# GpSimd takes the token numbers of the next expert block ahead of its waits for a block's values

## The diff under test

GpSimd takes the copy of the token numbers out of `scatter(b)` into a function of its own. It is called for block 0 ahead of the first scatter, and for block b+1 at the start of `scatter(b)`, ahead of the waits for the values of block b. The number of copies and scatters is the same.

```diff
-            def scatter(b, slot, rolled):
-                par = slot % 2
+            def take_numbers(b, slot):
                 pool.wait_ge(xg_in[slot], 4 * (b - slot) + 16)
                 if not isinstance(b, int) or b > 3:
-                    pool.wait_ge(added[par], 8 * (b - par) - 16)
+                    pool.wait_ge(added[slot % 2], 8 * (b - slot % 2) - 16)
                 pool.sem_inc(pool_held, 1)
                 pool.tensor_copy(idx_out[slot][:], xg[slot][:, D:D + 1]).then_inc(idx_out_done, 1)
+
+            def scatter(b, slot, rolled):
+
+                par = slot % 2
+                if not isinstance(b, int) or b < NBLOCK - 1:
+                    take_numbers(b + 1, (slot + 1) % 4)
                 landed = pool.value_load(others[0:1, bass.ds(b, 1)], min_val=16, max_val=8 * NBLOCK + 8) if rolled else None
                 pool.wait_ge(idx_out_done, b + 1)
                 pool.wait_ge(y_done, b + 1)
...
+            take_numbers(0, 0)
             for b in range(4):
                 scatter(b, b, False)
```

More of the change, by code:

```diff
@@ L1642, in _ @@
             pool.wait_ge(experts_known, 2)
+            def take_numbers(b, slot):
+                pool.wait_ge(xg_in[slot], 4 * (b - slot) + 16)
+                if not isinstance(b, int) or b > 3:
+                    pool.wait_ge(added[slot % 2], 8 * (b - slot % 2) - 16)
+                pool.sem_inc(pool_held, 1)
+                pool.tensor_copy(idx_out[slot][:], xg[slot][:, D:D + 1]).then_inc(idx_out_done, 1)
             def scatter(b, slot, rolled):
                 par = slot % 2
-                pool.wait_ge(xg_in[slot], 4 * (b - slot) + 16)
-                if not isinstance(b, int) or b > 3:
-                    pool.wait_ge(added[par], 8 * (b - par) - 16)
-                pool.sem_inc(pool_held, 1)
-                pool.tensor_copy(idx_out[slot][:], xg[slot][:, D:D + 1]).then_inc(idx_out_done, 1)
+                if not isinstance(b, int) or b < NBLOCK - 1:
+                    take_numbers(b + 1, (slot + 1) % 4)
                 landed = pool.value_load(others[0:1, bass.ds(b, 1)], min_val=16, max_val=8 * NBLOCK + 8) if rolled else None
```

## The program it belongs to

```python
logits = xf @ router_w.T
topk_vals, topk_idx = jax.lax.top_k(logits, 2)
topk_weights = jax.nn.softmax(topk_vals, axis=-1)
gate = jax.nn.silu(jnp.einsum('nd,edf->enf', xf, w1))
value = jnp.einsum('nd,edf->enf', xf, w2)
expert_out = jnp.einsum('enf,efd->end', gate * value, w3)
out = jnp.sum(expert_out[topk_idx, tok] * topk_weights[..., None], axis=1)
h = h + out
```

## Baseline

| | before |
|---|---|
| time, median of 3 runs (lowest to highest) | 1374.62 us (1373.54 to 1374.99) |
| the profiled execution: its own time / its span | 1372.92 us / 1371.2 us |
| granted TensorE clock, mean of the span | 0.98 |
| TensorE matmul busy | 1306.1 us (95%) |
| VectorE busy | 813.6 us (59%) |
| ScalarE busy | 777.4 us (57%) |
| GpSimd busy | 563.0 us (41%) |
| scatters of the last stage (L1661) | 71, from issue to landing 4.4 / 4.7 / 9.6 us (min / median / max) |

### Profiler output for the unedited kernel

How to read it: one execution, slowest core, us unless ns; L and a number is a source line. 1 busy time by engine, 2 the same in 40 slices (tenths; PEclk the granted TensorE clock), 3 DMA queues, 4 the chain that set the end, 5 groups by cost and what they waited for, 6 DMA issues and landing times. The chain is left out here.

```text
span 1371.2 us, 33146 instructions
## 1 busy us (share of the span) xinstructions
PE 1306.1 (95%) x10531; PEld 1033.4 (75%) x10532; DVE 813.6 (59%) x1722; ACT 777.4 (57%) x3019; POOL 563.0 (41%) x682
## 2 busy tenths in 40 slices
PE   6999999999999879999999999998489999999997
PEld 5998888988889758777777777776356766666665
DVE  5645555445555558888888888986534343343443
ACT  6767677676676648777777777776112222222221
POOL 2556554544545222324444444445523333333333
PEclk9999999999999989999999999998699999999999
DMA  7143333433223224434443333335896565555564
GB/s 286 43 163 128 124 115 106 131 107 115 92 99 100 90 66 152 153 135 146 162 175 125 138 123 131 131 109 169 293 312 113 103 102 101 105 100 102 107 99 79
DMA packets 82750, 179.25 MB, mean 131 GB/s; under 512 B 11296, under 2 KB 12832, under 8 KB 82080
## 3 DMA queue, kind: packets, MB, share of 16 engines
q1 hardware_dynamic: 49904, 98.87, 21.4%
q0 software_dynamic: 23152, 61.93, 19.3%
q10 hardware_dynamic: 9648, 17.88, 4.8%
HBM read 93.93 MB, written 89.49 MB: 134 GB/s over the span
## 5 line engine op out<-in xcount | busy, mean ns | idle before, releaser
L1661 POOL DMA_INDIRECT out<-d_y,d_idx_out x71 | 110.9, 1562 | 245.2 <-DMA out<-d_y,d_idx_out 168.3
L1071 ACT ACTIVATE b_probs<-ab_bank,b_neg_max 128x128 f32<-128x128 f32 x512 | 182.1, 402 | 31.0 <-DVE b_neg_max L1186 31.0
L266 ACT ACTIVATE a_probs<-ab_bank,a_neg_max 128x64 f32<-128x64 f32 x512 | 153.2, 414 | 76.5 <-DVE a_neg_max L363 76.5
L1784 PE MATMUL d_bank<-halves,d_xg_T_hi 128*128 x568 | 185.9, 408 | 2.3 <-DVE d_xg_T_lo L1720 2.3
L456 PE MATMUL ab_bank<-a_x_hi,wqkv_hi 128*128 128x256 f32 x512 | 144.6, 282 | 12.3 <-DVE wqkv_lo L315 9.8
L456 PE MATMUL ab_bank<-a_x_hi,wqkv_lo 128*128 128x256 f32 x512 | 144.3, 282 | 0.0
L456 PE MATMUL ab_bank<-a_x_lo,wqkv_hi 128*128 128x256 f32 x512 | 144.2, 282 | 0.0
L1724 DVE TENSOR_TENSOR d_hidden<-d_gate,d_bank 128x256 f32<-128x256 f32 x71 | 29.9, 421 | 189.6 <-ACT d_gate L1601 189.6
L266 ACT ACTIVATION_READ_ACCUMULATOR a_probs<-ab_bank,a_neg_max 128x1 f32 x512 | 139.6, 307 | 0.0
L1799 PE MATMUL d_bank<-weights_arena,d_hidden_T 128*128 x284 | 135.7, 601 | 3.7 <-ACT d_hidden_T L1605 3.7
L259 ACT ACTIVATE a_k_blk<-ab_bank,a_bqk_sb 32x256 f32<-32x256 f32 x256 | 119.5, 467 | 32.7 <-PE ab_bank L456 29.5
(11 more groups left out here) (242 smaller groups left out, 3450.2 us busy)
## 6 DMA issues: line engine op xcount, KB each, us to landing
r_xrows<-xs_dram ACTq DMA_DIRECT2D x67, 260.5 KB, 2.8
halves<-halves_dram SPq DMA_DIRECT2D x16, 1024.0 KB, 12.7
a_x_raw<-x_pairs SPq DMA_DIRECT2D x16, 512.0 KB, 4.1
weights_arena<-w POOLq DMA_DIRECT2D x32, 256.0 KB, 3.3
h_dram<-h_out SPq DMA_DIRECT2D x32, 256.0 KB, 2.0
next_h<-h_dram SPq DMA_DIRECT2D x32, 256.0 KB, 2.7
h1b_dram<-h1b_out SPq DMA_DIRECT2D x32, 256.0 KB, 4.1
halves_dram<-chunk_hi POOLq DMA_DIRECT2D x32, 256.0 KB, 2.3
```

Of the source, the lines that this page charges most:

```text
L266: last = nc.scalar.activation(probs[a][:, h, :], bank[2 * a + i][:, (h % 8) * SEG:(h % 8 + 1) * SEG], ACT.Exp, bias=neg_max[a][:, h:h + 1] ...
L1071: last = nc.scalar.activation(probs[:, g, j, :], bank[g][:, j * P:(j + 1) * P], ACT.Exp, bias=neg_max[:, h:h + 1], accum_out=sums[:, h:h + 1])
L1661: pool.indirect_dma_start(out_dram, bass.IndirectOffsetOnAxis(idx_out[slot][:, 0:1], 0), y[par][:], None, compute_op=ALU.add).then_inc(add ...
L1784: last = nc.tensor.matmul(bank[2 + par][:], x[:, kt], w, start=n == 0, stop=n == 3 * KT - 1)
```

## Timing with the edit

New time over old: 0.998, so close to no change.

| | before | after |
|---|---|---|
| time, median of 11 runs each (lowest to highest) | 1374.62 us (1373.54 to 1376.37) | 1371.80 us (1370.87 to 1373.72) |
| the profiled execution: its own time / its span | 1372.92 / 1371.2 us | 1371.72 / 1370.0 us |
| TensorE matmul busy | 1306.1 us | 1306.4 us |
| mean granted TensorE clock | 0.98 | 0.981 |
| scatters, issue to landing, min / median / max | 4.4 / 4.7 / 9.6 us | 4.4 / 4.7 / 8.5 us |

The ratio is 0.998, with a 95% interval of 0.9971 to 0.9989: the kernel became 2.8 us faster.

A forecast was written before the change was run, and what follows sets the result against it. TensorE was taken to bound the last stage at 5.17 us a block. The 5.6 us step shrinks to 3.9, less 0.3 is 3.6, or 5.4 if scatter 2 lands normally; likeliest net 3.8, giving 1370.8 us, range 1368.6 to 1373.8.

The forecast's parts named there:

- No gain from the steady blocks or the end: Last stage's 60-odd steady blocks and its last scatter: scatters start on VectorE's values there, so nothing was expected.
- The slow landings as the condition: Start of last stage: scatters 0 and 1 land slowly beside the expert weights, 9.57 us for scatter 1.
- ScalarE held by its own order: Start of last stage: ScalarE waits 9.20 us for block 3's copy, a load heading its order; TensorE waits 2.76 us.
- The first step of the sum: `up` of block 6, waiting only for VectorE, starts about 1020.3 where it was 1025.94: 5.6 us earlier.
- The second step: `up` of block 7 begins near 1027.6, not 1031.55, if scatter 2's landing stays: a gain of 3.9 us.
- scatter 3's landing: After `up` of block 7: takes another 0.3 us from the 3.9 us gain and leaves 3.6.
- The rival, that moved loads slow scatter 1 by up to 1 us: Start of last stage: two loads move beside scatter 1; strongest slower way, about 3 us, 1377.6 us; chance of slower 0.04.
- Scatter 2 in the usual 4.7 us: Start of last stage: scatter 2 lands in 4.7 us without block 7's load beside it, making the gain 5.4 us.

## Review

### Why the prediction was right, and where it was off

In this part, scatter b is the indirect DMA of block b, and where a time is said to be counted from block 0's `down`, that instruction's start in the same profile is taken off (995.78 us before, 997.20 after), because executions come into the last stage at different times.

**Main cause.** In the kernel before, ScalarE's load of a later block stood in its instruction order ahead of the hidden values that TensorE needed, and the load waited for GpSimd's copy, which stood behind a scatter that waited for the slow landing of the one before it (9.57 us). The change takes the copy out from behind that scatter: ScalarE's 9.20 us wait ahead of block 4's hidden values became 1.50 us, TensorE's 2.76 us wait for them is gone, and the kernel went from 1374.62 to 1371.80 us. With the early copy kept but ScalarE made to wait for one more copy, the gain was gone: 1374.72 us beside 1374.92 us of the kernel before. ScalarE then stood 9.16 us again, and TensorE 2.76.

**No gain from the steady blocks or the end: right.** The prediction put all of the gain at the start of the last stage. With the copy early for blocks 1 to 7 alone the kernel took 1371.82 us, the same as the full change.

**The slow landings as the condition: right.** The prediction saw the first scatters land slowly beside the expert weights. With these 8 MB loaded later, the kernel before took 1365.91 us and the changed one 1366.84 us: no gain from the early copy, and 8 to 9 us from the loads. In the profiles the stage from block 0's `down` to the last scatter took 370.42 us before, 367.77 after, and 362.36 and 362.32 with late loads. So of the 8.06 us that the loads at the start of the stage cost, the change gave back 2.65. Of the other 5.41, TensorE's 3.13 us wait for what scatter 2 holds up is the largest part, and no copy shortens that landing. The Trainium skill says in "DMA: Bandwidth & Descriptors", section "Issuing engines are not separate DMA queues", that transfers started from different engines run on the same 16 DMA engines and interleave. The runs fit that: beside SyncE's weight loads the first two scatters issued by GpSimd landed in 8.0 to 9.6 us in both kernels, and the median over the kernel is 4.7.

**ScalarE held by its own order: right.** The prediction took the load at the head of ScalarE's order as what kept the hidden values back. The Trainium skill, "PSUM — Partial Sum Buffer", section "Engine vs sequencer instructions", calls ScalarE's queue a strict FIFO. The rows agree: with ScalarE's load held, the load was issued at 1020.40 us and the hidden values, behind it in the order, were taken at 1020.78.

**The first step of the sum: too small, and its time met by luck.** `up` of block 6 was expected near 1020.3 us, 5.6 us earlier, and came at 1020.06. But this execution entered the stage 1.42 us later. Counted from block 0's `down`, `up` of block 6 came 7.3 us earlier (1025.94 - 995.78 = 30.16 before, 1020.06 - 997.20 = 22.86 after). The forecast left VectorE's release by scatter 1 where it was. That scatter started 0.38 us earlier and landed in 8.46 us instead of 9.57, so VectorE was free 1.5 us earlier, and TensorE was busy for 11.97 of the 12 us from 1008 to 1020.

**The second step: right.** `up` of block 7 was to be 3.9 us earlier than its old start, on the condition that scatter 2 landed when it had. The old start, in the timeline of the kernel before:

```profile
1031.55 0.71 PE L1784 MATMUL d_bank<-halves,d_xg_T_hi 128*128 x2
```

Counted from block 0's `down` it came 3.87 us earlier (1031.55 - 995.78 = 35.77 before, 1029.10 - 997.20 = 31.90 after). The condition nearly held: scatter 2 landed 29.6 us after that `down` before and 30.0 us after. This bound is why the larger first step gave nothing more.

**The size: 3.8 us were forecast, 2.8 measured.** The missed term is TensorE's clock behind the wait that stays. The sum took off 0.3 us for scatter 3's landing and put nothing for the clock, so 3.6 us remained, and it settled on 3.8 because scatter 2 might land in 4.7 us. But scatter 2 landed in 8.04 us; scatter 3's landing held up VectorE and not TensorE; and TensorE, which had stood 3.13 us, ran most of `up` of block 7 at half clock. Here are stretches of both kernels, with the busy time of each engine, the granted clock, the DMA share and GB/s. Before:

```profile
1022.00:1025.00 3.00, 2.92 (x4) 1.37 (x5) 1.34 (x4) 0.71 (x2) 0.00 (x0) 0.50 0.97 270
...
1028.00:1031.00 3.00, 3.00 (x15) 1.96 (x14) 0.91 (x2) 1.34 (x3) 1.84 (x3) 1.00 0.88 172
```

After:

```profile
1022.00:1025.00 3.00, 3.00 (x13) 1.72 (x11) 0.00 (x0) 0.97 (x2) 0.00 (x0) 1.00 1.07 357
...
1028.00:1031.00 3.00, 2.58 (x7) 1.81 (x8) 1.20 (x5) 0.37 (x1) 2.77 (x4) 0.56 0.40 66
```

The clock was 0.50 of full speed from 1022 to 1025 us before, and full there after; but after, it was 0.56 from 1028 to 1031 us, where before it was full. The stall was not removed as a whole: a shorter one came two blocks later, and the half clock came with it. From `up` of block 7 to `up` of block 8 it took 6.40 us (1035.50 - 1029.10) instead of the usual 5.17: 1.23 us. The 3.87 us less this is 2.64, and the whole stage gained 2.65. A single pair of executions does not fix this closely, and the interval of the measured gain, 1.5 to 4.0 us, holds the 3.8 too. With the copy early for blocks 1 to 7 alone, the same two starts were 6.73 us apart (1028.35 and 1035.08), a price of 1.56 us, and the stage took 367.00 us, 3.42 less than before. Of the clock itself, the Trainium skill's "TensorE: Matmul & The Clock Gate", section "Part 1: The HAM clock gate", gives 1.2 GHz as the level after idling and 2.4 GHz as that of sustained work. The trace agrees: the pair of transpositions that took 0.38 us at 1019.59 took 0.69 us behind the idle time, at 1028.42.

**The rival, that moved loads slow scatter 1 by up to 1 us: not seen.** ScalarE's loads of blocks 6 and 7, before:

```profile
1010.72 0.34 ACTq L1593 DMA_DIRECT2D r_xrows<-xs_dram  x1
...
1021.19 0.34 ACTq L1593 DMA_DIRECT2D r_xrows<-xs_dram  x1
```

and those of blocks 6 and 8 after, with that of block 7 between them at 1014.59:

```profile
1009.43 0.34 ACTq L1593 DMA_DIRECT2D r_xrows<-xs_dram  x1
...
1021.12 0.34 ACTq L1593 DMA_DIRECT2D r_xrows<-xs_dram  x1
```

The load of block 6 was beside scatter 1 in both kernels, and only that of block 7 was new there. Scatter 1 landed in 8.46 us instead of 9.57.

**Scatter 2 in the usual 4.7 us, because the load of block 7 is no longer beside it: wrong.** The load of block 8 took that place, 2.00 us after the scatter's start where the load of block 7 had stood 2.01 us after it, and scatter 2 took 8.04 us instead of 6.2. Two things may have made it slower, and no run separates them. It started earlier beside the weights, of which the last landed 28.4 us after block 0's `down` before and 32.4 us after. And executions differ: with ScalarE held, where scatter 2 and the loads stood as before, it took 7.4 us.

### What to carry to other kernels

A wait in an engine's instruction order holds everything behind it: where one engine's load waits for another engine's small copy, look at what that copy itself stands behind. Before reordering such a chain, ask why the chain is slow; here moving the loads of weights that are needed only later gave 8 to 9 us where the reordering gave 2.8, and left the reordering nothing to gain. And when a removed stall is followed by a shorter one, price TensorE's clock at the new place too: here that took 1.23 of the 3.87 us by which `up` of block 7 had come earlier.

### What the runs showed that was not expected

With the weights in flight and the copies early, scatters 0, 1 and 2 all landed in 7.5 us or more. Here is the chain of waits with early copies for blocks 1 to 7 alone, 1005 to 1040 us:

```profile
1001.17 7.96 DMA out<-d_y,d_idx_out
...
1010.08 7.49 DMA out<-d_y,d_idx_out
...
1018.47 7.93 DMA out<-d_y,d_idx_out
```

With early copies in all blocks they were 7.98, 8.46 and 8.04 us, and before 8.36, 9.57 and 6.2. Starting a scatter earlier need not make it land earlier: in the kernel after, scatter 2 started 1.48 us earlier than before, counted from block 0's `down`, and landed no earlier.

A slow landing among the steady blocks cost TensorE nothing. With the weights loaded later, in the order of the kernel before, scatters 7 and 8 landed in 9.5 and 6.4 us beside the first 2 MB, and TensorE was busy for all of the 18 us from 1032 to 1050. At the start of the stage each scatter waits for the landing of the one before, and with 8 MB in flight they started 8.93 and 9.37 us apart in the kernel after, against 5.17 us for a block on TensorE. No run separates this order of waits from the larger amount in flight.
